# Mixed messages stored in order of position, 128-row distance operands and three E buffers in a two-layer graph network kernel

## The chip, the cores and the metric

The kernel runs on one core of one Trainium2 chip. The metric is the device time of one execution in microseconds. The profile is of one execution of the same program on the chip.

## The reference, cut to what matters

Sixteen batches of 1024 nodes with 256 features go through two layers. The first touches 25 nodes per batch and is done once, ahead of everything else. The second layer takes most of the time, and for each batch it computes:

```python
h = relu(layernorm(x))                                   # 1024 x 256
x_conv = relu(bn(conv17(relu(bn(conv1(h))))) + h)        # a convolution of 17 taps along the nodes
s = h @ w_se.T + b_se                                    # 1024 x 3
A = exp(-|s_n - s_m|^2) * adj                            # 1024 x 1024
x_nmp = A @ relu(h @ w_msg.T + b_msg)                    # the mixed messages, 1024 x 256
x_in = concatenate([x_conv, x_nmp], axis=-1)
gi, gh = x_in @ w_ih.T + b_ih, h @ w_hh.T + b_hh         # three gates of 256 each
r, z = sigmoid(gi_r + gh_r), sigmoid(gi_z + gh_z)
out = x + (1 - z) * tanh(gi_n + r * gh_n) + z * h
```

`adj` comes into the kernel with its rows and columns sorted by position modulo four: first the nodes 0, 4, 8 and so on, then 1, 5, 9, in tiles of 128. So the mixed messages come out of the matmul in that order of columns, while the convolution, `h` and the gates go by position.

## The kernel before, in words

Features stand on the 128 partitions (two chunks, `C = 2`) and the 1024 positions on the free axis (two halves of 512, `H = 2`). For precision each f32 operand is split into a high and a low f16 part, and a product is three f16 matmuls into one PSUM bank (high by high, high by low, low by high).

A loop over the batches runs on each engine with an order that is written out by hand (`body`, from L1114 on ScalarE, from L1390 on VectorE, from L1793 on TensorE). The last batch is outside the loop, and the loop's body holds two batches. In the order of TensorE a batch has three stages:

1. The mixing stage, from the first `distances` (L1805) to the end of `passing` (L1816). `distances(j)` makes 128x512 squared distances from two stacks of 24 rows, `RT` and `LT`; ScalarE takes the exponential into one of four `E` buffers (L1135); VectorE multiplies it by the adjacency (L1408); ScalarE writes its f16 part `a_hi` (L1144); GpSimd writes the rest `a_lo` (L1063) and so frees the `E` buffer, for which `exponential` waits (L1134). `passing` sums the mixed messages in PSUM (L1828). Between them stand the products of the convolution's spectrum (L1841), and VectorE turns them back into positions in many small steps. `distances` is issued two pieces ahead.
2. The gate stage, by `gate` (L1896, its matmul is L1902). ScalarE writes the mixed messages' high part `n_hi` (`nmp`, L1164 and L1172) and VectorE the low part `n_lo` (`nmp_low`, L1564 and L1569). They have no memory of their own: they lie in `RT`, `LT` and the first two `E` buffers, so the profile names the matmuls that read them by `RT`, `LT` and `E`. The sources of a gate are `from_h` (reads `h_hi`, `h_lo`), `from_n` (the mixed messages) and `from_c` (the convolution, tile `xc`). The first feature chunk runs for both halves together: 36 matmuls from h, then 36 from n, then 36 from c, which wait for the convolution's last step on VectorE (`xc_done`, L1561, ahead of which `nmp_low(1)`, `scaled` and `shifted` stand on VectorE). Then `second(0, ...)` does the other chunk for the first half and `second(1, ...)` for the second half, 54 matmuls each, with the next batch's transposes (L1724) and its first convolution (`conv1`, L1751) between. So 72 of a batch's 216 gate matmuls read the mixed messages.
3. From the first `messages` matmul of the next batch (L1766) over `windows` and `stacks` (L1797, transposes of the stacks `RS` and `LS`) to the first `distances`.

The mixed messages lie in the order of the adjacency's columns (position modulo four first), and the gates need positions. So `ordered` (L1913) hands the matmul the view `in_order` (L855): neighbouring columns of the moving operand lie 256 elements, 512 bytes, apart.

```python
def in_order(row, h):
    return row.rearrange("p (r n) -> p n r", r=FOUR)[:, h * P:(h + 1) * P, :]
```

Of the kernel before, what the change touches and what calls it, by code (L numbers as in the profile page):

```python
# [9 lines left out]
BF16 = mybir.dt.bfloat16  # L10
ALU = mybir.AluOpType
ACT = mybir.ActivationFunctionType
AX = mybir.AxisListType

P = 128
HALF = 512
WSCALE = 16.0
ASCALE = 256.0
# [13 lines left out]
STACK = 4 * len(PAIRS)  # L32
# [40 lines left out]
def build(nc, x, adj_t, adj_head, l0_w1, l0_w2, l0_b1, l0_b2, fusion_w, masks, ones_row, eye_d, weights, cols_d, row_d, out):  # L73
    B, N, D = x.shape
    HID = l0_w1.shape[-1]
    C = D // P
    HC = HID // P
    T = N // P
# [1 line left out]
    Q = B // PER  # L80
    FOUR = 4
    ADJ_RING = 4
    E_RING = 4
    ROWS = NODES + 3
    MW = D + 3

# [16 lines left out]
    with ExitStack() as ctx:  # L103
# [100 lines left out]
        with ExitStack() as l0:  # L204
            def sb(name, shape, dt=F32):
                return l0.enter_context(nc.sbuf_tensor(name, shape, dt))
# [617 lines left out]
        parts = [sb(f"part{i}", [P, T, 4], BF16) for i in range(3)]  # L824
        ssq = sb("ssq", [P, T, 3])
        nsq = sb("nsq", [P, T])
        RS = sb("RS", [P, T, STACK], BF16)
        LS = sb("LS", [P, T, STACK], BF16)
        RT = sb("RT", [P, N], BF16)
        LT = sb("LT", [P, N], BF16)  # L830
        E = sb("E", [P, E_RING, HALF])
# [20 lines left out]
        n_lo = (LT[:].bitcast(F16), rest[:, N:2 * N])  # L852


        def in_order(row, h):  # L855

            return row.rearrange("p (r n) -> p n r", r=FOUR)[:, h * P:(h + 1) * P, :]

        def out_rows(k):

# [172 lines left out]
        @block.gpsimd  # L1033
        def _(pool):

            def norm(b):

                pool.wait_ge(ln_var, b + 1)
                nc.gpsimd.tensor_tensor(rstd[:], rstd[:], half_neg[:, 0:T], ALU.pow).then_inc(pool_rstd, 1)  # L1039

            def minus(b):

                for lo, hi in MINUS:
                    pool.wait_ge(x_done, CHUNKS * b + hi)
                    cut = slice(IN_CHUNK * lo, min(IN_CHUNK * hi, WINDOWS))
                    n = cut.stop - cut.start
                    for c in range(C):
                        f = c * REAL + sine(1)
                        nc.gpsimd.tensor_tensor(XN_lo[:, c * SINES:(c + 1) * SINES, cut], X_lo[:, f:f + SINES, cut],  # L1049
                                                minus_one[:].unsqueeze(2).to_broadcast([P, SINES, n]), ALU.mult).then_inc(pool_minus, 1)  # L1050

            def message_low(b):
                for t in range(T):

                    pool.wait_ge(act_msg, T * b + t + 1)
                    nc.gpsimd.tensor_tensor(m_lo[:, t], mf[:, t % 4], m_hi[:, t], ALU.subtract).then_inc(pool_mlo, 1)  # L1056

            def body(b, p, q, last):
                minus(b)
                for j in range(PIECES):  # L1060

                    pool.wait_ge(act_ahi, PIECES * b + j + 1)
                    nc.gpsimd.tensor_tensor(a_lo[:, j % T], E[:, j % E_RING], a_hi[:, j % T], ALU.subtract).then_inc(pool_alo, 1)  # L1063
                if not last:
                    norm(b + 1)
                for m in range(C):
                    for h in range(H):
                        pool.wait_ge(act_cand, 4 * b + 2 * m + h + 1)
                        nc.gpsimd.tensor_tensor(res[:, m, h * HALF:(h + 1) * HALF], h_hi[:, p, m, h * HALF:(h + 1) * HALF],  # L1069
                                                cand[:, h], ALU.subtract).then_inc(pool_d, 1)  # L1070
                if not last:
                    message_low(b + 1)

            nc.gpsimd.memset(minus_one[:], -1.0).then_inc(minus_set, 1)
            pool.wait_ge(minus_set, 1)
            for buf in (RS, LS):
                nc.gpsimd.memset(buf[:], 0.0).then_inc(zero_stack, 1)
            norm(0)
            message_low(0)
            batches(pool, body)  # L1080

        @block.scalar
        def _(act):
# [29 lines left out]
            def body(b, p, q, last):  # L1113
# [12 lines left out]
                wait(act, pe_in, 4 * b)  # L1126
                for i, dst in enumerate((RT, LT)):
                    act.wait_ge(pe_stack, 2 * b + i + 1)
                    nc.scalar.activation(dst[0:STACK], ps[0:STACK, BANK_STACK[i], :].bitcast(BF16), ACT.Copy).then_inc(act_stack, 1)

                def exponential(j):

# [31 lines left out]
                def nmp(h):  # L1164

                    for d in range(C):
                        act.wait_ge(pe_piece, PIECES * b + (h + 1) * T)
                        if h == 0 and d == 0:
                            act.wait_ge(pe_dist, PIECES * (b + 1))
                        if h == 0 and d == 1:  # L1170
                            act.wait_ge(pool_alo, PIECES * (b + 1))
                        nc.scalar.activation(n_hi[d][:, h * HALF:(h + 1) * HALF], ps[:, BANK_NMP[h][d], :], ACT.Copy,  # L1172
                                             scale=1.0 / ASCALE).then_inc(act_nmp, 1)

                def hidden_gate(m, h):
# [76 lines left out]
        def _(dve):  # L1252
# [137 lines left out]
            def body(b, p, q, last):  # L1390
# [173 lines left out]
                def nmp_low(h):  # L1564

                    for d in range(C):
                        dve.wait_ge(act_nmp, 4 * b + 2 * h + d + 1)
                        cut = slice(h * HALF, (h + 1) * HALF)
                        nc.vector.scalar_tensor_tensor(n_lo[d][:, cut], ps[:, BANK_NMP[h][d], :],  # L1569
                                                       1.0 / ASCALE, n_hi[d][:, cut], ALU.mult, ALU.subtract).then_inc(n_done, 1)  # L1570

                for j in range(CHUNKS):
                    window_low(b, j)
# [131 lines left out]
        def _(pe):  # L1705
# [89 lines left out]
            def body(b, p, q, last):  # L1795

                def stacks():  # L1797

                    pe.wait_ge(stack_done, b + 1)
                    for i, src in enumerate((RS, LS)):  # L1800
                        for t in range(T):
                            ins = nc.tensor.transpose(ps[0:STACK, BANK_STACK[i], :].bitcast(BF16)[:, t * P:(t + 1) * P], src[:, t], eye_b[:])
                        ins.then_inc(pe_stack, 1)

                def distances(j):  # L1805

                    h, t = divmod(j, T)
                    if j == 0:
                        pe.wait_ge(act_stack, 2 * (b + 1))
                        pe.wait_ge(x_done, CHUNKS * (b + 1))  # L1810
                    if j >= 2:
                        pe.wait_ge(act_exp, PIECES * b + j - 1)
                    nc.tensor.matmul(ps[:, BANK_DIST[j % 2], :], LT[0:STACK, t * P:(t + 1) * P], RT[0:STACK, h * HALF:(h + 1) * HALF],  # L1813
                                     start=True, stop=True).then_inc(pe_dist, 1)

                def passing(j):  # L1816
# [93 lines left out]
                def operand(off, k, hi, lo):  # L1910
                    return (off, k, lambda h: hi[:, h * HALF:(h + 1) * HALF], lambda h: lo[:, h * HALF:(h + 1) * HALF])

                def ordered(off, k, hi, lo):  # L1913
                    return (off, k, lambda h: in_order(hi, h), lambda h: in_order(lo, h))

                from_h = [operand(OFF_HH, k, h_hi[:, p, k], h_lo[:, p, k]) for k in range(C)]
                from_c = [operand(OFF_IH, k, xc_hi[:, k], xc_lo[:, k]) for k in range(C)]
                from_n = [ordered(OFF_IH, C + k, n_hi[k], n_lo[k]) for k in range(C)]
                both = range(H)

                pe.wait_ge(act_exp, PIECES * (b + 1))
# [124 lines left out]
```

## Time and profile before

| | us |
|---|---|
| median of 3 runs (lowest, highest) | 3075.31 (3061.26, 3080.02) |
| the profiled execution: its time | 3075.15 |
| the profiled execution: its span in the trace | 3073.3 |
| prologue up to the first distance of the first batch | 198.96 |
| one batch without a clock drop in its last stage: mixing, gates, messages to distances (1102.68 to 1279.33) | 49.88, 107.19, 19.58 |

The span runs from the first to the last instruction; the time holds 1.85 us more around it. Matmuls are pipelined: the profile's duration of one contains its way through the array, and the rate is read from the distance of one start to the next. The granted clock is a share of 2.4 GHz; its two levels are 1.00 and 0.50, and a value between is a mean over a stretch.

### The profile page before, as it was taken

What the parts mean: (1) busy time and instruction counts of PE and PEld (TensorE: products, weight loads), DVE (VectorE), ACT (ScalarE), POOL (GpSimd) and SP (SyncE); (2) the same over time, 40 slices, a digit from 0 to 9 for tenths busy, and PEclk for the clock granted to TensorE, in tenths of its full rate; (3) what the DMA queues carried; (4) which work ended last, traced back from release to release, by engine and by line L of the source; (5) the groups of instructions that cost most, each with busy time, mean ns of one, the idle gap of its engine ahead of it and who ended that gap; (6) DMA issues with size and microseconds to landing.
All of it is one profiled execution on the core that took longest, in us unless ns stands there. A gap on an engine that the chain in (4) does not pass through costs nothing.

```text
span 3073.3 us, 55139 instructions
## 1 busy us (share of the span) xinstructions
PE 2940.6 (96%) x21584; PEld 1397.4 (45%) x21584; DVE 1594.9 (52%) x3549; ACT 1024.5 (33%) x1963; POOL 620.1 (20%) x574
## 2 busy tenths in 40 slices
PE   6879999999999999999999999999999999999998
PEld 5753443625345362534536253453625436262542
DVE  3565462835547273554727356472645638264452
ACT  2552332524233252423325242332514234152421
POOL 1031220403122040311204031120402113030210
PEclk6988887969888797988989788897978889797887
DMA  5420020202002020200202020020201102020100
GB/s 188 121 74 24 30 68 7 84 7 69 31 13 85 7 85 7 70 28 9 91 7 84 7 67 32 7 91 7 85 7 58 40 8 84 14 77 14 42 29 21
DMA packets 110802, 144.30 MB, mean 47 GB/s; under 512 B 9657, under 2 KB 75577, under 8 KB 110522
## 3 DMA queue, kind: packets, MB, share of 16 engines
q1 hardware_dynamic: 107019, 137.72, 13.9%
q8 instruction: 184, 3.01, 0.4%
q10 hardware_dynamic: 3504, 2.79, 0.4%
q14 instruction: 95, 0.78, 0.1%
HBM read 118.78 MB, written 21.70 MB: 46 GB/s over the span
## 4 chain that ended last, share of the span: by engine, by line
issue 62%; PE 18%; POOL 15%; DVE 1%; ACT 1%; DMA 1%; POOLq 0%; SPq 0%; DVEq 0%; ACTq 0%
PE ps L1902 9%; POOL a_lo L1063 9%; PE ps L1841 2%; POOL m_lo L1056 2%; PE ps L1828 2%; POOL a_hi L1069 2%; POOL spectrum L1049 2%; POOL rstd L1039 1%; PE ps L674 1%; PE ps L719 1%; DMA w_raw<-in_weights 1%; PE ps L1751 1%; PE ps L1813 0%; PE ps L749 0%; PE ps L775 0%
## 5 line engine op out<-in xcount | busy, mean ns | idle before, releaser
L1063 POOL TENSOR_TENSOR a_lo<-E,a_hi 128x512 f16<-128x512 f32 x256 | 337.4, 1318 | 372.4 <-ACT a_hi L1144 372.3
L1841 PE MATMUL ps<-spectrum,wf_hi 128*128 128x65 f16 x7936 | 399.8, 193 | 0.0
L1841 PEld LDWEIGHTS ps<-spectrum,wf_hi 128*128 128x128 f16 x7936 | 379.0, 97 | 43.6 <-issue 20.6
L1841 PE MATMUL ps<-spectrum,wf_lo 128*128 128x65 f16 x3968 | 384.4, 193 | 0.0
L1841 PEld LDWEIGHTS ps<-spectrum,wf_lo 128*128 128x128 f16 x3968 | 361.3, 97 | 15.1
L1902 PE MATMUL ps<-E,w_hi 128*128 128x512 f16 x384 | 357.0, 1040 | 0.0
L1353 DVE SCALAR_TENSOR_TENSOR a_lo<-tr,a_lo 128x512 f32<-128x512 f32 x64 | 42.9, 691 | 543.7 <-ACT tr L1190 543.7
L1359 DVE SCALAR_TENSOR_TENSOR a_lo<-ps,a_lo 128x512 f32<-128x512 f32 x64 | 42.8, 689 | 507.8 <-PE ps L1902 507.8
L1902 PE MATMUL ps<-xc,w_hi 128*128 128x512 f16 x768 | 306.0, 514 | 0.0
L1408 DVE SCALAR_TENSOR_TENSOR E<-E,adj 128x512 f32<-128x512 f32 x256 | 220.3, 866 | 111.5 <-DMA adj<-in_adj_t 55.5
L1069 POOL TENSOR_TENSOR a_hi<-h_hi,a_lo 128x512 f32<-128x512 f16 x64 | 74.0, 1167 | 1008.2 <-ACT a_lo L1205 1008.2
L1190 ACT ACTIVATE tr<-ps,gate_b 128x512 f32<-128x512 f32 x64 | 42.2, 685 | 591.7 <-PE ps L1902 591.1
L1135 ACT ACTIVATE E<-ps,nsq 128x512 f32<-128x512 f32 x256 | 173.6, 684 | 166.8 <-PE ps L1813 166.8
L1902 PEld LDWEIGHTS ps<-xc,w_hi 128*128 128x128 f16 x768 | 92.9, 121 | 270.7 <-issue 236.5
L1828 PE MATMUL ps<-a_lo,m_hi 128*128 128x512 f16 x512 | 194.1, 379 | 2.0 <-issue 2.0
L1828 PE MATMUL ps<-a_hi,m_hi 128*128 128x512 f16 x512 | 195.6, 382 | 0.3
L1828 PE MATMUL ps<-a_hi,m_lo 128*128 128x512 f16 x512 | 194.0, 379 | 0.0
L1902 PE MATMUL ps<-LT,w_hi 128*128 128x512 f16 x192 | 191.4, 1041 | 0.0
L1902 PE MATMUL ps<-RT,w_lo 128*128 128x512 f16 x192 | 191.3, 1040 | 0.0
L1902 PE MATMUL ps<-E,w_lo 128*128 128x512 f16 x192 | 191.2, 1040 | 0.0
L1902 PE MATMUL ps<-RT,w_hi 128*128 128x512 f16 x192 | 189.9, 1033 | 0.0
L1144 ACT ACTIVATE a_hi<-E 128x512 f16<-128x512 f32 x256 | 160.3, 626 | 81.3 <-DVE E L1408 81.2
(221 smaller groups left out, 4834.5 us busy)
## 6 DMA issues: line engine op xcount, KB each, us to landing
adj<-in_adj_t SPq DMA_DIRECT2D x256, 256.0 KB, 2.6
xrow<-in_x SPq DMA_DIRECT2D x16, 896.0 KB
tr<-in_x SPq DMA_DIRECT2D x32, 256.0 KB, 2.7
out<-c2f SPq DMA_DIRECT2D x32, 256.0 KB, 2.5
out<-tr SPq DMA_DIRECT2D x32, 256.0 KB, 2.9
w_raw<-in_weights SPq DMA_DIRECT2D x34, 128.0 KB, 3.6
turned_taps_d<-turned_taps SPq DMA_DIRECT2D x17, 256.0 KB, 3.7
tap_units<-turned_taps_d SPq DMA_DIRECT2D x9, 476.0 KB
```

Source lines behind the costliest of these rows:

```text
L1049: nc.gpsimd.tensor_tensor(XN_lo[:, c * SINES:(c + 1) * SINES, cut], X_lo[:, f:f + SINES, cut], minus_one[:].unsqueeze(2).to_broadcast([P, ...
L1056: nc.gpsimd.tensor_tensor(m_lo[:, t], mf[:, t % 4], m_hi[:, t], ALU.subtract).then_inc(pool_mlo, 1)
L1063: nc.gpsimd.tensor_tensor(a_lo[:, j % T], E[:, j % E_RING], a_hi[:, j % T], ALU.subtract).then_inc(pool_alo, 1)
L1069: nc.gpsimd.tensor_tensor(res[:, m, h * HALF:(h + 1) * HALF], h_hi[:, p, m, h * HALF:(h + 1) * HALF], cand[:, h], ALU.subtract).then_inc(p ...
L1135: nc.scalar.activation(E[:, j % E_RING], ps[:, BANK_DIST[j % 2], :], ACT.Exp, bias=nsq[:, j % T:j % T + 1]).then_inc(act_exp, 1)
L1144: nc.scalar.activation(a_hi[:, j % T], E[:, j % E_RING], ACT.Copy).then_inc(act_ahi, 1)
L1353: nc.vector.scalar_tensor_tensor(cand[:, h], tr[:, h], 1.0, cand[:, h], ALU.add, ALU.mult).then_inc(g_rh, 1)
L1359: nc.vector.scalar_tensor_tensor(cand[:, h], ps[:, BANK_IN[m][h], :], 1.0 / WSCALE, cand[:, h], ALU.mult, ALU.add).then_inc(g_cand, 1)
L1408: nc.vector.scalar_tensor_tensor(E[:, j % E_RING], E[:, j % E_RING], ASCALE, adj[:, j % ADJ_RING], ALU.mult, ALU.mult).then_inc(a_done, 1)
L1828: ins = nc.tensor.matmul(ps[:, BANK_NMP[h][d], :], w[:, t, cut], v[:, t], start=(t == 0 and n == 0), stop=(t == T - 1 and n == 2))
L1841: ins = nc.tensor.matmul(dst, wt[:, w, m * P:(m + 1) * P], data[:, v, 0:WINDOWS], start=(n == 0), stop=(n == count - 1))
L1902: out_ins[h] = nc.tensor.matmul(ps[:, banks[h], :], wt, v(h), start=(start and n == 0 and i == 0), stop=(stop and n == len(srcs) - 1 and i ...
```

## The change

The mixed messages are written in order of position, and the gates read them with the plain view:

- `nmp` and `nmp_low` write through `by_rest`: half h of the PSUM columns holds the positions with remainder 2h and 2h + 1, and each goes to every fourth column of the row (a step of four f16, 8 bytes). `nmp_low` reads `n_hi` through the same view. PSUM is read in order, as before.
- `from_n` uses `operand`, as `from_h` and `from_c` do. `in_order` and `ordered` are gone.
- `RS` and `LS` are padded so that the transposes of the stacks have 128 columns and fill all 128 rows: `LS` has 128 columns a tile (those past 24 are zero), `RS` keeps its pitch of 24 and the transposes read 128 columns from each tile's start. ScalarE copies 128 rows in place of 24, and `distances` contracts over 128 rows.
- The E ring has three buffers, so `exponential(j)` waits for `a_lo` of piece j - 3, not j - 4.

```diff
-    E_RING = 4
+    E_RING = 3
...
-        RS = sb("RS", [P, T, STACK], BF16)
-        LS = sb("LS", [P, T, STACK], BF16)
+        RSF = sb("RS", [P, (T - 1) * STACK + P], BF16)
+        RS = RSF[:, 0:T * STACK].rearrange("p (t s) -> p t s", s=STACK)
+        LS = sb("LS", [P, T, P], BF16)
...
-        def in_order(row, h):
-            return row.rearrange("p (r n) -> p n r", r=FOUR)[:, h * P:(h + 1) * P, :]
+        def by_rest(row, h):
+            return row.rearrange("p (n r) -> p r n", r=FOUR)[:, 2 * h:2 * h + 2, :]
...
-                    nc.scalar.activation(dst[0:STACK], ps[0:STACK, BANK_STACK[i], :].bitcast(BF16), ACT.Copy).then_inc(act_stack, 1)
+                    nc.scalar.activation(dst[:], ps[:, BANK_STACK[i], :].bitcast(BF16), ACT.Copy).then_inc(act_stack, 1)
...
-                        nc.scalar.activation(n_hi[d][:, h * HALF:(h + 1) * HALF], ps[:, BANK_NMP[h][d], :], ACT.Copy,
+                        nc.scalar.activation(by_rest(n_hi[d], h), ps[:, BANK_NMP[h][d], :].rearrange("p (r n) -> p r n", r=2), ACT.Copy,
                                              scale=1.0 / ASCALE).then_inc(act_nmp, 1)
...
-                        nc.vector.scalar_tensor_tensor(n_lo[d][:, cut], ps[:, BANK_NMP[h][d], :],
-                                                       1.0 / ASCALE, n_hi[d][:, cut], ALU.mult, ALU.subtract).then_inc(n_done, 1)
+                        nc.vector.scalar_tensor_tensor(by_rest(n_lo[d], h), ps[:, BANK_NMP[h][d], :].rearrange("p (r n) -> p r n", r=2),
+                                                       1.0 / ASCALE, by_rest(n_hi[d], h), ALU.mult, ALU.subtract).then_inc(n_done, 1)
...
-                            ins = nc.tensor.transpose(ps[0:STACK, BANK_STACK[i], :].bitcast(BF16)[:, t * P:(t + 1) * P], src[:, t], eye_b[:])
+                            src = LS[:, t] if i else RSF[:, t * STACK:t * STACK + P]
+                            ins = nc.tensor.transpose(ps[:, BANK_STACK[i], :].bitcast(BF16)[:, t * P:(t + 1) * P], src, eye_b[:])
...
-                    nc.tensor.matmul(ps[:, BANK_DIST[j % 2], :], LT[0:STACK, t * P:(t + 1) * P], RT[0:STACK, h * HALF:(h + 1) * HALF],
+                    nc.tensor.matmul(ps[:, BANK_DIST[j % 2], :], LT[:, t * P:(t + 1) * P], RT[:, h * HALF:(h + 1) * HALF],
...
-                from_n = [ordered(OFF_IH, C + k, n_hi[k], n_lo[k]) for k in range(C)]
+                from_n = [operand(OFF_IH, C + k, n_hi[k], n_lo[k]) for k in range(C)]
```

## Rows read from the trace of the kernel before

**Rows 1.** The page's first part: busy time, share of the span, instructions.

```profile
PE 2940.6 (96%) x21584; PEld 1397.4 (45%) x21584; DVE 1594.9 (52%) x3549; ACT 1024.5 (33%) x1963; POOL 620.1 (20%) x574
```

**Rows 2.** Gate stages of 15 batches by stretch: us, busy per engine, clock, DMA.

```profile
248.74:358.55 109.81, 109.81 (x282) 31.91 (x281) 37.70 (x71) 21.99 (x37) 5.09 (x4) 0.77 0.03 10
...
sum 1642.48, PE 1642.48 PEld 479.49 DVE 564.82 ACT 329.60 POOL 76.35; mean PE 109.50 PEld 31.97 DVE 37.65 ACT 21.97 POOL 5.09
```

**Rows 3.** Mixing stages of all 16 batches, the last one and the sum.

```profile
2907.27:2957.05 49.78, 49.78 (x858) 34.05 (x857) 39.84 (x88) 22.83 (x42) 20.51 (x16) 1.00 0.26 86
sum 799.47, PE 797.18 PEld 544.81 DVE 645.43 ACT 364.99 POOL 337.40; mean PE 49.82 PEld 34.05 DVE 40.34 ACT 22.81 POOL 21.09
```

**Rows 4.** Stretches from first messages matmul to first distance, three of 16.

```profile
537.62:558.90 21.28, 17.65 (x177) 15.31 (x176) 16.73 (x52) 15.58 (x37) 11.87 (x15) 0.88 0.01 2
720.34:742.46 22.12, 15.51 (x177) 14.02 (x176) 17.23 (x52) 15.53 (x37) 11.94 (x15) 1.00 0.02 5
901.29:920.86 19.57, 15.34 (x177) 14.08 (x175) 17.12 (x52) 15.41 (x37) 11.95 (x15) 1.00 0.01 2
```

**Rows 5.** Groups by line and form: busy us, mean ns, idle before.

```profile
L1902 PE MATMUL ps<-xc,w_hi 128*128 128x512 f16 x768 | 306.0, 514 | 0.0
L1828 PE MATMUL ps<-a_hi,m_hi 128*128 128x512 f16 x512 | 195.6, 382 | 0.3
L1902 PE MATMUL ps<-RT,w_hi 128*128 128x512 f16 x192 | 189.9, 1033 | 0.0
L1902 PE MATMUL ps<-h_hi,w_hi 128*128 128x512 f16 x384 | 134.3, 391 | 0.0
L1813 PE MATMUL ps<-RT,LT 24*128 24x512 bf16 x256 | 95.8, 384 | 2.0 <-ACT LT L1129 2.0
```

**Rows 6.** TensorE's timeline, one batch's gates: start, duration, instructions; last row: last batch.

```profile
1152.56 0.59 PE L1902 MATMUL ps<-h_hi,w_hi 128*128 128x512 f16 x2
...
1160.33 1.89 PE L1902 MATMUL ps<-RT,w_hi 128*128 128x512 f16 x2
...
1191.39 1.89 PE L1902 MATMUL ps<-xc,w_hi 128*128 128x512 f16 x4
...
1203.33 1.02 PE L1902 MATMUL ps<-RT,w_hi 128*128 128x512 f16 x1
1204.18 1.04 PE L1902 MATMUL ps<-LT,w_hi 128*128 128x512 f16 x1
...
1225.59 1.91 PE L1724 MATMUL ps<-eye,xrow 128*128 128x128 f32 x16
...
3060.09 0.63 PE L1902 MATMUL ps<-xc,w_lo 128*128 128x512 f16 x1
```

**Rows 7.** Parts of the same batch's gate stage by stretch, columns as in rows 2.

```profile
1160.33:1191.39 31.06, 31.06 (x37) 4.39 (x36) 10.15 (x19) 2.52 (x4) 0.00 (x0) 0.56 0.05 17
1191.39:1200.74 9.35, 9.35 (x38) 3.92 (x36) 1.98 (x9) 2.53 (x4) 1.64 (x1) 0.83 0.01 2
...
1237.22:1243.32 6.10, 6.10 (x49) 5.16 (x48) 3.70 (x6) 2.24 (x4) 0.00 (x0) 0.86 0.28 89
```

**Rows 8.** VectorE's timeline in the same batch, around its last step for the convolution.

```profile
1156.95 0.68 DVE L1569 SCALAR_TENSOR_TENSOR LT<-ps,RT 128x512 f16<-128x512 f32 x1
...
1158.15 2.22 DVE L1546 SCALAR_TENSOR_TENSOR c2f<-spectrum,bn_psum,h_hi 128x512 f32<-128x512 f32 x2
...
1166.57 1.36 DVE L1561 SCALAR_TENSOR_TENSOR xc<-tr,xc 128x512 f16<-128x512 f32 x2
```

**Rows 9.** ScalarE's timeline in the same batch, from the candidates to the next gate.

```profile
1204.10 1.32 ACT L1205 ACTIVATE a_lo<-a_lo,cols 128x512 f32<-128x512 f32 x2
...
1210.23 0.69 ACT L1181 ACTIVATE a_lo<-ps,gate_b 128x512 f32<-128x512 f32 x1 [2.83 <-DVE a_hi L1379]
```

**Rows 10.** The next batch's piece 0 on GpSimd, and exponential 3 on ScalarE.

```profile
1282.06 1.16 POOL L1063 TENSOR_TENSOR a_lo<-E,a_hi 128x512 f16<-128x512 f32 x1 [3.75 <-ACT a_hi L1144]
...
1283.71 0.69 ACT L1135 ACTIVATE E<-ps,nsq 128x512 f32<-128x512 f32 x1 [0.36 <-PE ps L1813]
```

More of the change, by code:

```diff
@@ L1075, in _ @@
             pool.wait_ge(minus_set, 1)
-            for buf in (RS, LS):
+            for buf in (RSF, LS):
                 nc.gpsimd.memset(buf[:], 0.0).then_inc(zero_stack, 1)
@@ L1567, in nmp_low @@
                         dve.wait_ge(act_nmp, 4 * b + 2 * h + d + 1)
-                        cut = slice(h * HALF, (h + 1) * HALF)
-                        nc.vector.scalar_tensor_tensor(n_lo[d][:, cut], ps[:, BANK_NMP[h][d], :],
-                                                       1.0 / ASCALE, n_hi[d][:, cut], ALU.mult, ALU.subtract).then_inc(n_done, 1)
+                        nc.vector.scalar_tensor_tensor(by_rest(n_lo[d], h), ps[:, BANK_NMP[h][d], :].rearrange("p (r n) -> p r n", r=2),
+                                                       1.0 / ASCALE, by_rest(n_hi[d], h), ALU.mult, ALU.subtract).then_inc(n_done, 1)
                 for j in range(CHUNKS):
@@ L1799, in stacks @@
                     pe.wait_ge(stack_done, b + 1)
-                    for i, src in enumerate((RS, LS)):
+                    for i in range(2):
                         for t in range(T):
-                            ins = nc.tensor.transpose(ps[0:STACK, BANK_STACK[i], :].bitcast(BF16)[:, t * P:(t + 1) * P], src[:, t], eye_b[:])
+                            src = LS[:, t] if i else RSF[:, t * STACK:t * STACK + P]
+                            ins = nc.tensor.transpose(ps[:, BANK_STACK[i], :].bitcast(BF16)[:, t * P:(t + 1) * P], src, eye_b[:])
                         ins.then_inc(pe_stack, 1)
@@ L1911, in operand @@
                     return (off, k, lambda h: hi[:, h * HALF:(h + 1) * HALF], lambda h: lo[:, h * HALF:(h + 1) * HALF])
-                def ordered(off, k, hi, lo):
-                    return (off, k, lambda h: in_order(hi, h), lambda h: in_order(lo, h))
                 from_h = [operand(OFF_HH, k, h_hi[:, p, k], h_lo[:, p, k]) for k in range(C)]
                 from_c = [operand(OFF_IH, k, xc_hi[:, k], xc_lo[:, k]) for k in range(C)]
-                from_n = [ordered(OFF_IH, C + k, n_hi[k], n_lo[k]) for k in range(C)]
+                from_n = [operand(OFF_IH, C + k, n_hi[k], n_lo[k]) for k in range(C)]
                 both = range(H)
```

## The prediction

> **What bounds the kernel now.** I read the page's busy times first, then the time by stretch, the groups by form, the timeline of TensorE, and last the timelines of the engines that must keep up. TensorE is busy for 96% of the span, VectorE for 52%, and no other for more than half [rows 1]. Busy is not fast, so the stretches come next. A batch has three: the gates took 1642.48 us in 15 batches, 109.5 each, and TensorE never stopped in them [rows 2]; the mixing took 799.47 us in 16, 50.0 each, at full clock [rows 3]; from the messages to the first distance it is 19.6 to 22.3 [rows 4]. The gates are the largest, and there VectorE works for 37.7 us of the 109.5 and ScalarE for 22.0 [rows 2]: the stage goes by TensorE alone.
>
> In it three groups do the same work, 128x512 of f16 against 128x128 weights, with unequal durations: 391 ns from h, 514 from xc, 1033 from RT [rows 5]. The timeline gives the rate. The 36 matmuls from h run from 1152.56 to 1160.33, 0.216 us each; the 36 from n to 1191.39, 31.06 us, 0.863 each [rows 6], four times as long. It is not the clock alone: while these 36 run the granted clock falls from 1.00 to 0.50 (mean 0.56) [rows 7], but in the second half a matmul from n that follows others at full clock also takes 0.85, from 1203.33 to 1204.18 [rows 6]. So reading columns 512 bytes apart sets the pace, at either clock. The clock is a second cost: the 36 matmuls from xc behind them took 9.35 us at 0.83 instead of 7.77, and conv1 6.10 at 0.86 [rows 7].
>
> **The change part by part.** *Reads of n.* The matmuls from n get the view that those from h have, so I price them at 0.216. A gate stage then has 216 matmuls at 0.216 = 46.6 us, the 16 transposes at 1.8 (1.91 in the row, with the last one's way out, which overlaps the next matmul) [rows 6], and conv1's 6.10 x 0.86 = 5.25 at full clock [rows 7]: 53.6 us, if TensorE waits for nothing.
>
> *What is late next.* From the stage's start (1152.56) TensorE would be through with h at 7.77 and with n at 15.54. The low parts of n are done at 5.6 (L1569 ends where L1546 begins, 1158.15), so the matmuls from n don't wait; xc is done at 15.37 (1166.57 + 1.36), 0.17 us ahead of its use [rows 6, 8]. Before, this cover was 23 us; now it is gone. Whatever VectorE takes longer in `nmp_low` (two operations for each half, all ahead of xc) is paid in full beyond 0.17.
>
> *The write to every fourth column.* No row shows this step. Below, the same operation with neighbouring columns: 0.60 from start to start (1.20 for two, 1156.95 to 1158.15). Above, the nearest with steps: L1546 writes f32 64 bytes apart and reads f16 32 bytes apart, 2.22 for two, 1.11 each [rows 8], so 0.51 more. A gain is excluded, as the element count is the same. I take 0.07, near the lower end, since 8 bytes is a far smaller step than 32 or 64: 4 x 0.07 = 0.28, less 0.17, with the signal some 0.2 us of wait a batch. At the upper end it is 2.04 - 0.17 and a signal, 1.95. On ScalarE, where `nmp` has 3 us before VectorE reads the second half, I take nothing; it would cost from 1.5 us an operation on.
> The Trainium skill weighs here too ("SBUF — State Buffer", the note on cachelines): SBUF has lines of 16 bytes, and accesses run at full rate if each line is hit at least twice, so up to eight bf16 apart are free. The old read, with one hit a line, should be slow by it, and the trace agrees (0.863 against 0.216); the new write has two hits a line and would cost nothing, 3 us less in the sum; no run here shows that yet.
>
> *The other engines in the second chunk.* With the first chunk through at 23.5, the second runs to 35.2 for the first half; the transposes end at 36.9, and `second(1, "hn")` then needs the next hidden gate out of its bank. Its chain: candidates on VectorE (1.3) and normalised rows on ScalarE (2.1) after 23.7, then from the candidates' tanh to the hidden gate 6.13 (1204.10 to 1210.23) [rows 9]: 33.3 to 34.0, 2.9 ahead of need. The low part of the next h comes about 1.9 ahead of conv1, by the same kind of sum. So no wait, but margins of 2 to 3 us where there were tens.
>
> *Three E buffers.* `exponential(j)` waits one piece earlier for GpSimd. The tightest is piece 3: `a_lo` of piece 0 ends at 1283.22 and exponential 3 starts at 1283.71, 0.49 later [rows 10]; later pieces have more. Cost 0; behind a wait would stand `high` and `copied` on ScalarE, and TensorE with `distances`.
>
> *128 rows.* A matmul of 24 rows takes 384 ns and one of 128 rows 382 [rows 5], so `distances` costs nothing. The 16 transposes of the stacks take at most what the 16 of f32 take, 1.91 [rows 6]; I take no change, with 1 us a batch as the other end. The larger clearing of LS stands in the prologue ahead of a wait for VectorE.
>
> **The sum**, against the profiled execution. 15 gate stages at 53.6 + 0.2 = 53.8 make 807 in place of 1642.5: -835.5. The last batch has no transposes and no conv1: its gates ran from 2957.05 [rows 3] to 3060.5 [rows 6], 103.5, and become 46.8: -56.7. In the stretch after, a batch in which the clock was still low took 21.28 against 19.57 [rows 4]; seven of 16 show 0.88 or 0.89, four of them in the loop's middle at 1.7 each, and three at the loop's jump, which I count at nothing: -6.8. The 2.5 us of a jump (22.12 against 19.57) stay, as do mixing and prologue. Together -899.0: span 3073.3 - 899.0 = 2174.3, and with the 1.85 around it 2176.1. The profiled time is 0.16 under the median of the runs, so I say 2176 for the median.
>
> **The rivals.**
> 1. *VectorE's write costs as L1546.* 1.95 of wait a batch instead of 0.2: 1.75 x 16 = 28, 2204. For: 1.11 against 0.60 in the rows. Against: its steps are four and eight times as wide. If the write slowed fourfold as TensorE's read does, `nmp_low` takes 7.2 more, xc is done at 22.6 instead of 15.4: 7.1 x 16 = 114, 2290.
> 2. *The chain of the second chunk becomes the bound.* It decides from a lengthening of 1.9 us on; each us beyond costs 16. Its operations on VectorE and GpSimd now lie closer and can slow each other. At 5 us over, 80: 2256.
> 3. *The clock falls elsewhere.* TensorE waits for VectorE in `windows` every batch. If this drops the clock each time, 1.7 x 16 = 27: 2203. Against: stretches with that wait in them are at 1.00 throughout [rows 4].
> 4. *The columns' step is not the cause* (it is the place, RT, LT and E): the matmuls stay at 0.863, VectorE's 2 us lie under 23 us of cover, and the time is 3075. Against: `distances` reads RT too, at 384 ns [rows 5].
> 5. *Slower: as 4, and the third buffer binds.* In the mixing stage the loop is exponential, weighing, `a_hi`, `a_lo`. It decides when `a_lo` ends over 0.49 us later; if each of 13 waits a batch then cost one `a_lo` of 1.3 (L1063's 337.4 us over 256), 17 us a batch, 275 in all: 3350. Alone, without 4, it would take 275 off the gain and still be faster. Against: TensorE is full throughout mixing, so ScalarE waits for `distances`, not for GpSimd.
>
> **How the numbers follow.** Forecast, between 2160 and 2190: 0.64. Rival 1: 0.17, of which 0.03 for the fourfold price. Rival 2: 0.09. Rival 3: 0.06. Rival 4: 0.02. Rival 5: 0.02. The range runs from 2155, where also the loop's jumps vanish and the step costs nothing, to 2240, which holds rivals 1 and 3 with 1 us a batch of transposes and a mild rival 2. About 1% is what a measurement of this kernel can tell from no change: faster 0.96, within it 0.02, slower 0.02.
>
> **What would show it.** Right: the RT, LT and E groups of L1902 near 390 ns at a spacing of 0.216, the gate stage near 54 us at a clock of 1.00, mixing at 50, and TensorE's only new wait one for xc below 0.5 us. Wrong in a step: L1569 above 0.9 us (rival 1); a wait of TensorE's on ScalarE or VectorE in the second chunk (2); a clock under 1.00 past `windows` (3); 1033 ns kept (4); ScalarE idle ahead of L1135 released by GpSimd (5). Anything above 2260 means that a stage other than the gates grew.

## The result and the profile after

The changed kernel took 2173.73 us (median of 4 runs, 2170.68 to 2177.85), the kernel before beside it 3068.93 (4 runs, 3061.26 to 3080.02): a ratio of 0.7082, 95% interval 0.7053 to 0.7111. The forecast was 2176.0, with a range of 2155 to 2240. The number was met partly by luck, as the stages show: three terms were each off by 19 to 47 us, and they cancel.

The profiled execution took 2177.85 us with a span of 2176.1. The page's first part, in answer to [rows 1]:

```profile
PE 2006.2 (92%) x21584; PEld 1322.6 (61%) x21584; DVE 1625.6 (75%) x3549; ACT 1063.2 (49%) x1963; POOL 637.3 (29%) x574
```

TensorE lost 934 us of busy time (2940.6 less 2006.2) with the same number of matmuls. VectorE and ScalarE gained 31 and 39, so something has become dearer there.

The gate stages of 15 batches, in answer to [rows 2]: one batch and the sum (us, busy and count of PE, PEld, DVE, ACT and POOL, granted clock, DMA share, GB/s).

```profile
991.57:1047.09 55.52, 53.95 (x281) 27.47 (x280) 39.61 (x75) 22.95 (x37) 5.09 (x4) 1.00 0.07 20
...
sum 834.85, PE 809.31 PEld 412.06 DVE 596.19 ACT 344.23 POOL 76.30; mean PE 53.95 PEld 27.47 DVE 39.75 ACT 22.95 POOL 5.09
```

The mixing stages of 16 batches, in answer to [rows 3]: one and the sum.

```profile
944.18:991.57 47.39, 46.81 (x859) 33.45 (x857) 40.79 (x85) 24.15 (x42) 22.26 (x16) 1.00 0.42 135
...
sum 752.68, PE 747.65 PEld 534.90 DVE 642.04 ACT 387.68 POOL 353.13; mean PE 46.73 PEld 33.43 DVE 40.13 ACT 24.23 POOL 22.07
```

The stretches from the first messages matmul to the first distance, in answer to [rows 4]: two of 15 and the sum.

```profile
1422.84:1442.36 19.52, 15.01 (x177) 14.07 (x176) 16.97 (x52) 15.46 (x37) 11.97 (x15) 1.00 0.01 3
...
1671.63:1694.00 22.37, 17.86 (x177) 15.79 (x176) 16.97 (x52) 15.55 (x37) 12.01 (x15) 0.85 0.01 2
...
sum 328.39, PE 251.60 PEld 225.46 DVE 255.07 ACT 233.28 POOL 179.60; mean PE 16.77 PEld 15.03 DVE 17.00 ACT 15.55 POOL 11.97
```

Against the prediction's own terms (the same 15 stretches summed to 316.15 before, so with 6.8 taken off 309.4 was forecast):

| term, us | before | predicted | after | off by |
|---|---|---|---|---|
| 15 gate stages | 1642.5 | 807.0 | 834.9 | +27.9 |
| gates of the last batch, to its last matmul | 103.5 | 46.8 | 48.5 | +1.7 |
| 16 mixing stages | 799.5 | 799.5 | 752.7 | -46.8 |
| 15 stretches from messages to distances | 316.2 | 309.4 | 328.4 | +19.0 |
| up to the first distance | 198.96 | 198.96 | 198.81 | -0.15 |
| span | 3073.3 | 2174.3 | 2176.1 | +1.8 |

Now the groups by line and form, in answer to [rows 5] (gates are L1904 here, `distances` L1815):

```profile
L1904 PE MATMUL ps<-xc,w_hi 128*128 128x512 f16 x768 | 212.9, 379 | 25.1 <-DVE xc L1563 25.1
...
L1904 PE MATMUL ps<-h_hi,w_hi 128*128 128x512 f16 x384 | 129.9, 379 | 0.0
...
L1815 PE MATMUL ps<-RT,LT 128*128 128x512 bf16 x256 | 94.1, 378 | 2.1 <-ACT LT L1131 2.1
L1904 PE MATMUL ps<-RT,w_hi 128*128 128x512 f16 x192 | 65.1, 380 | 2.0 <-DVE E L1570 1.9
```

All sources of a gate take 379 or 380 ns, so the main step is as forecast: 1033 ns from RT became 380. Two things are new. TensorE waits 25.1 us for xc, and the mixing stage is shorter although a distance lasts about as long as before (378 ns, 384 before). The timeline of TensorE in one batch's gates, in answer to [rows 6], shows the first:

```profile
991.57 0.59 PE L1904 MATMUL ps<-h_hi,w_hi 128*128 128x512 f16 x2
...
999.51 0.60 PE L1904 MATMUL ps<-RT,w_hi 128*128 128x512 f16 x2
...
1006.86 0.59 PE L1904 MATMUL ps<-E,w_lo 128*128 128x512 f16 x2
1009.01 1.04 PE L1904 MATMUL ps<-xc,w_hi 128*128 128x512 f16 x4 [1.56 <-DVE xc L1563]
```

The 36 matmuls from n run from 999.51 to 1007.3, 0.216 each, at full clock. Then TensorE stands for 1.56 us. VectorE's timeline in the same batch, in answer to [rows 8]:

```profile
997.01 1.30 DVE L1570 SCALAR_TENSOR_TENSOR LT<-ps,RT 128x512 f16<-128x512 f32 x1
998.10 1.36 DVE L1570 SCALAR_TENSOR_TENSOR E<-ps,E 128x512 f16<-128x512 f32 x1
999.24 2.22 DVE L1548 SCALAR_TENSOR_TENSOR c2f<-spectrum,bn_psum,h_hi 128x512 f32<-128x512 f32 x2
...
1007.60 1.35 DVE L1563 SCALAR_TENSOR_TENSOR xc<-tr,xc 128x512 f16<-128x512 f32 x2
```

The two low parts take 2.23 us from start to start (997.01 to 999.24), where they took 1.20. With the other two, in the mixing stage, that is 2.06 us a batch ahead of xc, which is done at 1008.95, 17.38 after the stage's start and not 15.37. The waits of TensorE (in total, times, longest):

```profile
PE ps L1787 <- DVE spectrum L1389: 43.2, 16, 3.2
PE ps L1904 <- DVE xc L1563: 25.1, 16, 1.6
PE ps L1738 <- ACT LT L1131: 19.2, 15, 1.3
PE ps L1787 <- issue: 17.3, 6, 3.2
```

Three of the four were there before (41.1, 15.0 and 15.6 us in all); the wait for xc is the new one.

### The profile page after: what moved, and what is told of

Read it like the earlier page. It is cut to its first block, busy times and chain, and to the rows that moved or that the text cites. A ratio compares the mean times of both kernels' runs of the same rounds, so it can differ in the third digit from the quotient of the medians.

```text
span 2176.1 us, 55140 instructions
## 1 busy us (share of the span) xinstructions
PE 2006.2 (92%) x21584; PEld 1322.6 (61%) x21584; DVE 1625.6 (75%) x3549; ACT 1063.2 (49%) x1963; POOL 637.3 (29%) x574
## 4 chain that ended last, share of the span: by engine, by line
issue 58%; POOL 23%; PE 10%; DVE 5%; DMA 1%; ACT 1%; POOLq 1%; SPq 0%; DVEq 0%; ACTq 0%
POOL a_lo L1065 14%; POOL m_lo L1058 3%; POOL spectrum L1051 3%; POOL a_hi L1071 2%; PE ps L1904 2%; PE ps L1843 2%; POOL rstd L1041 1%; PE ps L674 1%; PE ps L1830 1%; PE ps L719 1%; DMA w_raw<-in_weights 1%; PE ps L749 1%; DVE spectrum L1424 1%; PE ps L1752 0%; PE ps L775 0%
## 5 line engine op out<-in xcount | busy, mean ns | idle before, releaser
L1065 POOL TENSOR_TENSOR a_lo<-E,a_hi 128x512 f16<-128x512 f32 x256 | 353.1, 1389 | 312.4 <-ACT a_hi L1146 311.3
L1904 PE MATMUL ps<-xc,w_hi 128*128 128x512 f16 x768 | 212.9, 379 | 25.1 <-DVE xc L1563 25.1
L1787 PE MATMUL ps<-fmat,work 128*128 128x256 f16 x768 | 131.4, 310 | 60.5 <-DVE spectrum L1389 43.2
L1041 POOL TENSOR_TENSOR rstd<-rstd,half_neg 128x8 f32<-128x8 f32 x16 | 26.2, 1638 | 444.3 <-DVE rstd L1273 444.3
L1904 PEld LDWEIGHTS ps<-xc,w_hi 128*128 128x128 f16 x768 | 73.9, 98 | 119.8 <-DVE xc L1563 32.9
L1904 PE MATMUL ps<-h_hi,w_lo 128*128 128x512 f16 x384 | 129.9, 379 | 0.0
L1904 PE MATMUL ps<-h_lo,w_hi 128*128 128x512 f16 x384 | 129.9, 379 | 0.0
L1904 PE MATMUL ps<-h_hi,w_hi 128*128 128x512 f16 x384 | 129.9, 379 | 0.0
L1904 PE MATMUL ps<-xc,w_lo 128*128 128x512 f16 x384 | 129.9, 379 | 0.0
L1389 DVE TENSOR_TENSOR spectrum<-ps,spectrum 128x512 f16<-128x512 f32 x144 | 89.5, 658 | 44.8 <-ACT spectrum L1124 41.1
```

Source lines behind the costliest of these rows:

```text
L1389: nc.vector.tensor_tensor(X_lo[:, :, cut], ps[:, BANK_DFT[j % 4], 0:C * REAL * n].rearrange("p (f w) -> p f w", w=n), X_hi[:, :, cut], ALU ...
L1787: ins = nc.tensor.matmul(bank[:, c * own:(c + 1) * own], v[:, j, cut], fmat[:, s, 0:own], start=(n == 0), stop=(j == 0 and n == 2))
L1904: out_ins[h] = nc.tensor.matmul(ps[:, banks[h], :], wt, v(h), start=(start and n == 0 and i == 0), stop=(stop and n == len(srcs) - 1 and i ...
```

## The experiments

Every run has its three sums from its own profile, in us:

| run | 15 gate stages | 16 mixing stages | 15 stretches after | median |
|---|---|---|---|---|
| before | 1642.5 | 799.5 | 316.2 | 3068.93 |
| after | 834.9 | 752.7 | 328.4 | 2173.73 |
| e1 24 rows again | 833.0 | 800.4 | 315.5 | 2212.06 |
| e2 and four E buffers | 833.1 | 798.6 | 317.0 | 2210.90 |
| e3 plain writes | 805.6 | 749.0 | 330.3 | 2141.92 |
| e4 before with 128 rows | 1642.7 | 749.6 | 314.8 | 3020.03 |
| e5 VectorE's writes plain | 804.8 | 750.4 | 331.8 | 2149.03 (one run) |
| e6 a step of 4 bytes | 804.8 | 748.7 | 327.6 | 2139.19 (one run) |
| e7 a gate ahead of the wait | 816.2 | 748.4 | 323.8 | 2149.51 |
| e8 matmuls in the wait | 835.0 | 750.4 | 315.2 | 2163.29 |
| e9 both | 815.1 | 749.5 | 315.9 | 2139.53 |
| e10 after, again | 835.2 | 748.4 | 324.0 | 2173.56 |
| e11 64 rows | 832.9 | 797.4 | 318.5 | 2211.01 |
| e12 72 rows | 834.8 | 755.1 | 325.4 | 2176.66 |

The traces of e3 to e10 hold 64 of the 256 distances (all their weight loads are there), and the first of every batch is among the missing. In these eight rows a mixing stage is therefore counted from its second distance, 0.216 us late. Set beside the other rows, their mixing is 3.5 us more than the table has it and their stretches 3.2 less; among themselves they compare as they stand.

**e1 and e2: which part makes the mixing stage shorter?** e1 takes the stacks back to 24 rows; e2 also gives E its fourth buffer again, so that it is the change of the gates' operands alone.

```diff
-                    nc.tensor.matmul(ps[:, BANK_DIST[j % 2], :], LT[:, t * P:(t + 1) * P], RT[:, h * HALF:(h + 1) * HALF],
+                    nc.tensor.matmul(ps[:, BANK_DIST[j % 2], :], LT[0:STACK, t * P:(t + 1) * P], RT[0:STACK, h * HALF:(h + 1) * HALF],
...
-    E_RING = 3
+    E_RING = 4
```

(The padding of RS and LS and the copy of 128 rows are undone too; the second pair of lines stands in e2 alone.)

> The changed kernel with the stacks, their transposes, the copies and the distances back at 24 rows; reads and writes of n and the three E buffers stay as changed. If the 128 rows shorten the mixing stage (a matmul of 24 rows among those of 128 costs 0.19 us more, 16 a batch): mixing back from 47.0 to 49.9 us a batch, the time near 2174 + 46 = 2220. If, as the prediction priced it, the rows cost and give nothing and mixing is shorter for another reason (other timing of VectorE and DMA after shorter gates): mixing stays at 47 and the time within 5 us of 2174.

> As e1_rows24, and with four E buffers again: what is left of the change is the order of reads and writes of n alone. If the third buffer is free, as predicted: within 5 us of e1_rows24. If the exponential's waits for GpSimd that the changed kernel's trace shows (3.7 us in all) reach the end: up to 10 us under it. If the fourth buffer hid much more than the trace shows: 20 us or more under it.

Measured: e1 2212.06 us (2208.85 to 2216.20), ratio 0.7209 (0.7188 to 0.7230); e2 2210.90 (2208.89 to 2213.35), ratio 0.7201 (0.7180 to 0.7222). The mixing stages are back at 800.4 and 798.6, the gates stay at 833. So the 128 rows shorten the mixing, by 3 us a batch, and beside 24 rows the third buffer costs nothing that shows (1.2 us between the two, intervals that overlap). Four buffers beside 128 rows were not run. There ScalarE's exponential waits for GpSimd's `a_lo`, 3.7 us in all in the changed kernel, and e1 shows no such wait; so a cost isn't excluded, but TensorE is idle for only 5.0 us in the 16 mixing stages (752.68 less 747.65).

**e4: the 128 rows alone, on the kernel before.** The same lines, put into the kernel before, with the ring of three buffers.

> The kernel before with 128 rows and three E buffers, but the old order of writes and the old reads of n 512 bytes apart. If the order of reads is the main gain and the rows a second one of 16 x 3: near 3069 - 46 = 3023, gates unchanged at 107 to 112 us with 863 ns a matmul from n. If rows do nothing alone: within 10 us of 3069. If the three buffers bind without the shorter gates: slower than 3069.

Measured: 3020.03 us (3018.72 to 3030.20), ratio 0.9846 (0.9814 to 0.9879), so 50 us less than the 3070.1 beside it. The sum of its mixing stages:

```profile
sum 749.58, PE 734.89 PEld 533.48 DVE 638.29 ACT 365.26 POOL 351.08; mean PE 45.93 PEld 33.34 DVE 39.89 ACT 22.83 POOL 21.94
```

Counted from the first distance that is 753.0, so 46.4 us of the gain lie in the mixing stages and 4.6 in the stretches after (316.2 to 311.5); the gates are unchanged. Here the 128 rows are worth 50 us, in the changed kernel 38 (2212.06 to 2173.73): in these two profiles 13 us of it went back in the stretches after (328.4 against 315.5). How much goes back changes from one execution to the next: in e10 and e11 it is 2.3 us there and 2.3 in the gates. e8 takes the stretches up.

**e11 and e12: is it the number of rows, or a limit?** The changed kernel, with distances that contract over 64 and over 72 rows (those past 24 hold zeros in one operand).

```diff
-                    nc.tensor.matmul(ps[:, BANK_DIST[j % 2], :], LT[:, t * P:(t + 1) * P], RT[:, h * HALF:(h + 1) * HALF],
+                    nc.tensor.matmul(ps[:, BANK_DIST[j % 2], :], LT[0:64, t * P:(t + 1) * P], RT[0:64, h * HALF:(h + 1) * HALF],
```

> The changed kernel with distances that contract over 64 rows in place of 128 (rows past 24 hold zeros in one operand, so the sums are the same). If any matmul whose rows differ from its neighbours' 128 loses 0.19 us, it costs as with 24 rows: mixing 49.8 us, 2212 us. If the cost goes with how few rows there are, it lies between: 48 us and about 2190 us. If only very short operands lose, 46.8 us and 2174 us.

> The same with 72 rows. If any number of rows other than 128 loses 0.19 us: mixing 49.8 us, 2212 us. If the cost goes with how few rows there are: about 48 us, 2190 us, and less than with 64. If it hangs on whether the rows fit into a half of the array: 46.8 us and 2174 us here, and 49.8 us and 2212 us with 64 rows.

> The changed kernel itself, beside the others on the same chip: 2174 us, mixing 46.4 to 47.4 us, gate stages 55.5 us. It gives the differences of the other three of this call without a change of chip.

Measured, all on one chip: 64 rows 2211.01 us (2209.00 to 2213.00), ratio 0.7209 (0.7197 to 0.7220); 72 rows 2176.66 (2172.64 to 2184.41), ratio 0.7101 (0.7084 to 0.7118); 128 rows 2173.56 (2167.41 to 2176.49), ratio 0.7086 (0.7074 to 0.7099). So 64 rows cost as much as 24, and 72 as little as 128: it is a limit between 64 and 72, not the count. The timeline of TensorE around a distance shows the price, first in the changed kernel:

```profile
946.04 0.19 PE L1843 MATMUL ps<-spectrum,wf_hi 128*128 128x65 f16 x1
946.08 0.38 PE L1815 MATMUL ps<-RT,LT 128*128 128x512 bf16 x1
946.29 0.19 PE L1843 MATMUL ps<-spectrum,wf_hi 128*128 128x65 f16 x1
```

The same with 64 rows (e11):

```profile
963.92 0.20 PE L1843 MATMUL ps<-spectrum,wf_hi 128*128 128x65 f16 x1
964.05 0.39 PE L1815 MATMUL ps<-RT,LT 64*128 64x512 bf16 x1
964.36 0.20 PE L1843 MATMUL ps<-spectrum,wf_hi 128*128 128x65 f16 x1
```

And with 24 rows, in the kernel before:

```profile
1281.30 0.19 PE L1841 MATMUL ps<-spectrum,wf_hi 128*128 128x65 f16 x1
1281.43 0.38 PE L1813 MATMUL ps<-RT,LT 24*128 24x512 bf16 x1
1281.74 0.20 PE L1841 MATMUL ps<-spectrum,wf_hi 128*128 128x65 f16 x1
```

From the start of the matmul ahead of the distance to the start of the one behind it are 0.25 us with 128 rows and 0.44 with 64 and with 24. The durations (378 and 386 ns) hide this; the starts show it: the distance begins 0.13 after the matmul ahead of it, not 0.04, and what follows begins 0.31 after it, not 0.21. The weight loads go with it. In the changed kernel:

```profile
946.04 0.10 PEld L1815 LDWEIGHTS ps<-RT,LT 128*128 128x128 bf16 x1
946.08 0.10 PEld L1843 LDWEIGHTS ps<-spectrum,wf_hi 128*128 128x128 f16 x1
```

And in e11:

```profile
964.04 0.09 PEld L1815 LDWEIGHTS ps<-RT,LT 64*128 64x128 bf16 x1
964.36 0.10 PEld L1843 LDWEIGHTS ps<-spectrum,wf_hi 128*128 128x128 f16 x1 [0.23 <-issue]
```

With 128 rows the load for the next matmul starts with the distance itself, at 946.08, and is hidden behind it. With 64 rows it isn't: the distance's own load begins 0.12 us after the matmul ahead of it, 0.08 before that one's end in the profile, and the next load 0.32 after its own, 0.08 before the distance's end. With 72 rows the spacing is that of 128. Sixteen distances by 0.19 make the 3.0 us a batch.

The Trainium skill has a rule that fits ("TensorEngine Tiling (Array Packing)", "Available Configurations" and "Key Properties"): it lists tiling modes of the array with 64 and with 32 rows, and a change of mode drains TensorE. The runs agree: 24 and 64 rows pay, 72 and 128 don't. That a plain matmul over few rows sets such a mode is my reading; no run shows the mode itself, or whether a row of neighbours with 64 rows would be spared.

**e3, e5 and e6: what of the strided write costs?** e3 writes both parts of n to neighbouring columns, e5 only VectorE's part (it still reads `n_hi` with the step), e6 halves the step to two f16. In all three the columns of n then don't stand in order of position.

```diff
-                        nc.vector.scalar_tensor_tensor(by_rest(n_lo[d], h), ps[:, BANK_NMP[h][d], :].rearrange("p (r n) -> p r n", r=2),
-                                                       1.0 / ASCALE, by_rest(n_hi[d], h), ALU.mult, ALU.subtract).then_inc(n_done, 1)
+                        cut = slice(h * HALF, (h + 1) * HALF)
+                        nc.vector.scalar_tensor_tensor(n_lo[d][:, cut], ps[:, BANK_NMP[h][d], :],
+                                                       1.0 / ASCALE, n_hi[d][:, cut], ALU.mult, ALU.subtract).then_inc(n_done, 1)
...
-            return row.rearrange("p (n r) -> p r n", r=FOUR)[:, 2 * h:2 * h + 2, :]
+            return row.rearrange("p (k n r) -> p r k n", r=2, k=2)[:, h, :, :]
```

(The first pair is e3's, whose `nmp` writes plainly as well; the second is e6's whole edit.)

> The changed kernel with both parts of n written to neighbouring columns, so the columns of n reach the gates out of place (the work is the same, the gates' values are those of other positions). If the step of 8 bytes is what lengthened the writes (VectorE 683 to about 1320 ns, ScalarE 592 to about 1340): both back to 590 to 690 ns, xc done 2.0 us earlier, its wait gone, gate stage 53.7 in place of 55.6, time near 2174 - 30 = 2144. If the lengthening has another cause (two engines at the same memory): durations and time as in the changed kernel.

> The changed kernel with the low part of n written to neighbouring columns by VectorE while it still reads n_hi at every fourth column; ScalarE's writes as changed (the low parts reach the gates out of place). If the write with the step is what VectorE pays for: L1570 back near 690 ns. If it is the read with the step: still near 1320 ns. If each pays a part: between.

> The changed kernel with both parts of n written to every second column (4 bytes) and not every fourth, on both engines, and read so by VectorE (n reaches the gates out of place). If any step other than neighbours costs the same: VectorE near 1320 ns, ScalarE near 1340. If the step in bytes decides (lines of 16 bytes, more hits in each): both under 900 ns, near 690 and 600 at best, and the time near 2150.

Measured: e3 2141.92 us (2134.69 to 2146.47), ratio 0.6968 (0.6945 to 0.6992), so 32 us under the changed kernel, with gates at 53.7 us a batch and no wait for xc. That is the forecast's 53.6 for a stage in which TensorE waits for nothing. e5 took 2149.03 and e6 2139.19. The groups of the four writes, in the changed kernel:

```profile
L1570 DVE SCALAR_TENSOR_TENSOR E<-ps,E 128x512 f16<-128x512 f32 x32 | 43.1, 1348 | 0.0
L1570 DVE SCALAR_TENSOR_TENSOR LT<-ps,RT 128x512 f16<-128x512 f32 x32 | 41.4, 1294 | 0.0
...
L1174 ACT ACTIVATE RT<-ps 128x512 f16<-128x512 f32 x32 | 42.0, 1312 | 83.5 <-PE ps L1830 83.5
```

in e3, with neighbouring columns on both:

```profile
L1571 DVE SCALAR_TENSOR_TENSOR E<-ps,E 128x512 f16<-128x512 f32 x32 | 21.8, 681 | 0.0
...
L1174 ACT ACTIVATE RT<-ps 128x512 f16<-128x512 f32 x32 | 18.8, 587 | 94.0 <-PE ps L1831 94.0
```

in e5, where VectorE reads with the step and writes without it:

```profile
L1571 DVE SCALAR_TENSOR_TENSOR E<-ps,E 128x512 f16<-128x512 f32 x32 | 21.7, 677 | 0.0
...
L1174 ACT ACTIVATE RT<-ps 128x512 f16<-128x512 f32 x32 | 42.0, 1313 | 83.0 <-PE ps L1831 83.0
```

and in e6, with a step of 4 bytes on both:

```profile
L1570 DVE SCALAR_TENSOR_TENSOR E<-ps,E 128x512 f16<-128x512 f32 x32 | 22.9, 714 | 0.0
...
L1174 ACT ACTIVATE RT<-ps 128x512 f16<-128x512 f32 x32 | 23.7, 742 | 92.8 <-PE ps L1830 92.8
```

The write makes the cost, not the read: e5 keeps the strided read and is at 677 ns. The size of the step decides: neighbours 681, 4 bytes 714, 8 bytes 1348 on VectorE; 587, 742 and 1312 on ScalarE. Nor is it two engines at the same memory: in e5 ScalarE's writes stay at 1313 while VectorE's are short. ScalarE's longer writes alone (e5) leave the gates at 53.65, so the step that I called free there was free. Only VectorE's stand ahead of xc.

**e7: work for TensorE in place of the wait.** The second chunk's hidden gate of the first half needs no convolution, so it goes ahead of the wait for xc.

```diff
-                pe.wait_ge(xc_done, 4 * (b + 1))
-                gate(BANK_R[0], 0, from_c, both, False, True)
...
-                for which in ("hn", "r", "z", "in"):
+                second(0, "hn")
+                pe.wait_ge(xc_done, 4 * (b + 1))
+                gate(BANK_R[0], 0, from_c, both, False, True)
...
+                for which in ("r", "z", "in"):
```

> The changed kernel with the six matmuls of the second chunk's hidden gate for the first half (they need no xc) ahead of TensorE's wait for xc. If that wait (1.57 us a batch) is paid in full: 6 x 0.216 = 1.3 us of it is filled, gate stage near 54.4, time 16 x 1.3 = 21 less, near 2153. If other waits take its place: less than 8 us gained.

Measured: 2149.51 us (2146.21 to 2154.24), ratio 0.7003 (0.6988 to 0.7018). The wait for xc fell from 25.1 to 4.3 us, the gates to 54.4 a batch. The cost of the write is there as before, but 21 of 25 us are covered.

**e8: the clock after the gates.** TensorE waits in `windows` for VectorE, 3.2 us. e8 has it run eight 512-column matmuls there, once the last products are out, which nothing reads.

```diff
                 else:
+                    if j == 4:
+                        pe.wait_ge(msg_f, T * (b + 1))
+                        for _ in range(8):
+                            nc.tensor.matmul(ps[:, BANK_OUT[0], :], w_hi[:, 0:P], w_hi[:, 0:HALF], start=True, stop=True)
                     pe.wait_ge(x_done, CHUNKS * b + j - 3)
```

> The changed kernel with eight more matmuls of 512 columns whose result nothing reads, in TensorE's wait of 3.2 us in windows; 1.7 us of work that adds to no path. If the wait's idleness is what makes the clock fall in the stretch after the gates: drops gone or rarer there (they are in 14 of 15 stretches in the changed kernel), the stretches near 19.6 to 20 us and 22 at a jump, time down by up to 16 x 1.7 = 27, near 2150. If the clock falls for another reason (the many short matmuls and waits around): as many drops, and the time as before or a few us more.

Measured: 2163.29 us (2159.86 to 2164.35), ratio 0.7039 (0.7026 to 0.7052), 10 us under the changed kernel though it does more. To read why, one stretch of the changed kernel, cut into pieces (columns as above):

```profile
1679.63:1681.63 2.00, 0.67 (x11) 0.51 (x8) 1.86 (x6) 1.97 (x6) 1.68 (x3) 1.00 0.01 4
1681.63:1683.63 2.00, 0.10 (x1) 0.10 (x2) 1.87 (x15) 2.00 (x6) 0.00 (x0) 0.75 0.00 0
1683.63:1685.63 2.00, 2.00 (x15) 1.51 (x16) 1.64 (x3) 0.34 (x2) 0.28 (x1) 0.50 0.00 0
1685.63:1687.63 2.00, 2.00 (x18) 1.57 (x17) 0.69 (x1) 1.26 (x4) 1.66 (x2) 0.50 0.00 0
1687.63:1689.63 2.00, 2.00 (x18) 1.52 (x16) 0.88 (x2) 1.04 (x3) 0.00 (x0) 0.54 0.00 0
```

The matmul behind the wait (start, duration, and the idle time ahead of it):

```profile
1683.53 0.82 PE L1787 MATMUL ps<-fmat,work 128*128 128x256 f16 x3 [3.23 <-DVE spectrum L1389]
```

The granted clock falls to 0.50, 1.2 GHz, within the wait, and stays there for 6.8 us, for nearly six of them with TensorE at work. In the timeline of e8 the wait is filled so far:

```profile
679.14 1.89 PE L1784 MATMUL ps<-w_hi 128*128 128x512 f16 x8
682.53 0.50 PE L1791 MATMUL ps<-fmat,work 128*128 128x256 f16 x3 [1.50 <-DVE spectrum L1389]
```

The products after the wait start at the same point of the stage as without the filling (11.9 us after its start in both), and at full clock: the three matmuls of L1787 that took 0.82 us behind the wait of the changed kernel take 0.50 here. A clock under 1.00 showed in 13 of 15 stretches of the changed kernel (not the 14 of the expectation; 11 of 15 in e10), and in 4 of 15 in e8, all four at the loop's jump, where TensorE waits for its own instructions. The stretches summed to 315.2 us, 8.8 less than in e10, whose stretches are counted from the same matmuls.

So it is TensorE's idleness in this wait that brings the clock down. It isn't all: the same wait of 3.23 us stands in 1422.84 to 1442.36 above without a fall, and in the kernel before only 7 of 15 stretches had one. In every run with the faster gates and an unfilled wait it was 10 to 14 of 15, in the two with the old gates (before and e4) 7. Nor does a fall always cost time. In e1's stretch 808.59 to 830.65, at the loop's jump, the clock is at 0.50 for 3 us with TensorE at work, and the next wait for VectorE is then 1.31 us long in place of 2.64: the stretch takes 22.06 us, as 2525.99 to 2548.05 does in the kernel before, without a fall. Why the wait more often brings a fall behind short gates is not settled.

**e9: both together.**

> Both edits that helped alone together: the second chunk's hidden gate of the first half ahead of the wait for the convolution, and eight matmuls that nothing reads in TensorE's wait before the windows. If the two costs are separate, as I hold, their gains add: 24.2 us (2173.7 to 2149.5) and 10.4 us (to 2163.3) make 2139 us, with gate stages near 54.4 us and stretches after them near 19.7 us within the loop's body. Rival: both shift the same wait (with a shorter gate stage VectorE comes to the windows relatively later), and the sum is not more than the first alone: 2149 us.

Measured: 2139.53 us (2138.95 to 2142.12), ratio 0.6976 (0.6966 to 0.6986), against 2173.56 for the changed kernel on the same chip: 34.0 us, the sum of e7's and e8's. One stretch in the loop's body and the sum:

```profile
1645.73:1665.47 19.74, 16.90 (x185) 14.81 (x185) 17.18 (x52) 15.46 (x37) 11.96 (x15) 1.00 0.02 7
...
sum 315.90, PE 261.48 PEld 226.19 DVE 258.45 ACT 233.01 POOL 179.28; mean PE 17.43 PEld 15.08 DVE 17.23 ACT 15.53 POOL 11.95
```

The two costs are separate, and this is the fastest version that computes the reference's output: it beats both kernels.

## Why the prediction was right in its number and wrong in three steps

- **Reads of n at 0.216.** Right: 0.216 a matmul at a clock of 1.00, and 53.7 us for a stage without the wait (e3), where 53.6 was worked out. With the full clock that came with it, this step takes a stage from 109.5 us to 53.7, and is why the total is near. Rival 4 (the place, not the step) is out.
- **What is late next.** Right in its place: xc, with a cover of 0.17 us. Whatever VectorE lost came back nearly in full: 2.06 us a batch more on VectorE, and gates that take 55.66 a batch where e3's take 53.70, 1.57 of it as the wait for xc.
- **The write to every fourth column at 0.07.** Wrong, a term mis-sized. It is 0.51 an operation (1.115 from start to start against 0.60). The upper end, taken from L1546, was 1.11 and came true in size, though no run says that L1546's steps cost for the same reason; rival 1's 28 us stand against the 27.9 and 1.7 by which the gates are off. I went to the lower end since 8 bytes seemed near to neighbours; e6 shows that 4 bytes are, and 8 are not. The rule of the Trainium skill that I set beside it ("SBUF — State Buffer", the note on cachelines) would have made this step free. Here the measurement decides against it for writes, which take twice the time on both engines; the strided read of VectorE in e5 was free.
- **ScalarE's writes at nothing.** Right in the sum (e5), though each takes 1312 ns in place of 588.
- **128 rows at nothing.** Wrong, and a gain. I compared the durations of matmuls of 24 and 128 rows, 384 and 382 ns [rows 5], and took that for the cost. The cost lay between the starts: 0.19 us for each of 256 distances, 48.6 us, of which 46.8 came (47.6 in e10, counted from the first distance). The rows of the kernel before held it: a matmul between neighbours of another shape had to be looked at from start to start, as I had done for the gates. The transposes of the stacks, where I left room for 1 us a batch, cost nothing: an undisturbed stretch is 19.52 us, against 19.57 before.
- **The clock drops after the gates, -6.8.** Wrong in the sign. I put them down to the slow gates and took them off; they came more often, and the stretches grew by 12.2 in place of shrinking by 6.8 (by 4.6 in e10, counted from the first distance). Rival 3 named the mechanism with 27 us for all batches; 19.0 came. What I held against it (that the same wait left the clock at 1.00 in some stretches) was true and didn't decide.
- **Three E buffers at nothing.** Right beside 24 rows (e1 against e2); beside 128 rows not shown, and there within the 5.0 us for which TensorE is idle in mixing.
- **The second chunk's chain.** Right: in the gates TensorE waits for nothing but xc and, for 0.3 us at most, the low parts of n, and never for ScalarE or GpSimd.

So two rivals came true beside the forecast, +28 and +19, and a gain that I had priced at nothing, -47, hid them. By these sums the time without the gain would have been some 2223 us; e1, which takes the gain away, measured 2212. That the number came out within 3 us is luck; that the gates would fall to near 54 us is not.

## What to carry to other kernels

Price a matmul by the distance of the starts ahead of it and behind it, not by its duration: a contraction over 24 or 64 rows between full ones cost 0.19 us here, half ahead of it and half behind, and padding it past 64 rows took that away. When an operand's layout is turned from the reader to the writer, the step moves with it: it pays where the writer has slack, and what it adds must be set against the margin of the next event on the path. After a stage has been made much shorter, look again at the waits that were there all along: they can be filled with matmuls, useful ones first.

## What the runs showed that I had not expected

A write in steps of 4 bytes costs 5% on VectorE and 26% on ScalarE; in steps of 8 bytes both need about twice the time (681 to 1348 ns, 587 to 1312). A matmul that contracts over 24 or 64 rows among matmuls of 128 costs 0.19 us more than one of 72. And work that nothing needs made the kernel 10 us faster, since it kept TensorE's clock at 2.4 GHz.
